# MetaFormer block: pair bias from raw x, normalised behind the product, with its table transposed on chip

**Profiler page.** The page is one execution under the profiler, slowest core; times in us unless marked ns, Lnnn a source line. Parts: engine busy times, 40 slices in busy tenths (PEclk is TensorE's granted clock), DMA queues, the critical chain, the costliest instruction groups (busy, mean ns, idle before and its releaser), DMA issues. The chain is left out here.

```text
span 3465.3 us, 129528 instructions
## 1 busy us (share of the span) xinstructions
PE 3369.7 (97%) x33796; PEld 2882.1 (83%) x33796; DVE 2949.4 (85%) x13540; ACT 3238.1 (93%) x9601; POOL 2957.3 (85%) x5348
## 2 busy tenths in 40 slices
PE   6879999999999999999999999999999999999997
PEld 2348888888888888888888888888888888888886
DVE  8968888888888888888888888888888888888885
ACT  7979999999999999999999999999999999999995
POOL 7857888888888888888888888888888888888887
PEclk9989999999999999999999999999999999999998
DMA  6520111101111111111111111111111111001110
GB/s 199 179 71 28 32 32 32 30 30 30 31 32 32 32 32 32 32 32 32 32 32 32 32 32 32 32 32 32 32 32 32 32 32 31 30 31 31 32 33 15
DMA packets 148515, 138.41 MB, mean 40 GB/s; under 512 B 14660, under 2 KB 147704, under 8 KB 148344
## 3 DMA queue, kind: packets, MB, share of 16 engines
q1 hardware_dynamic: 148472, 137.92, 13.0%
HBM read 103.26 MB, written 34.60 MB: 40 GB/s over the span
## 5 line engine op out<-in xcount | busy, mean ns | idle before, releaser
L741 ACT ACTIVATE prob<-prob,neg_max 128x256 f32<-128x256 f32 x2048 | 1022.9, 513 | 1.1 <-DVE neg_max L967 1.1
L967 DVE CUSTOM_DVE_ANT_0 prob<-bank,neg_bias 128x256 f32<-128x256 f32 x2048 | 779.6, 418 | 247.1 <-PE bank L532 244.6
L1054 DVE TENSOR_TENSOR Y<-bank,wt 128x384 f32<-128x384 f32 (+1 forms) x1536 | 735.6, 506 | 27.2 <-PE bank L470 14.2
L749 ACT ACTIVATE prob<-prob,rsum 128x256 f32<-128x256 f32 x1536 | 703.4, 513 | 0.0
L1235 POOL TENSOR_TENSOR Y<-Y 128x512 f32<-128x512 f32 x512 | 661.0, 1291 | 0.0
L758 ACT COPY pT<-bank 128x512 f32<-128x512 f32 x1024 | 526.0, 600 | 131.3 <-PE bank L547 129.5
L470 PE MATMUL bank<-we_hi,tt_hi 128*128 128x384 f32 (+1 forms) x1536 | 541.8, 353 | 1.1 <-ACT pT L758 1.0
L561 PE MATMUL bank<-pT,v_s 128*64 128x256 f32 x4096 | 501.7, 387 | 0.1
L470 PE MATMUL bank<-we_lo,tt_hi 128*128 128x384 f32 (+1 forms) x1536 | 491.9, 320 | 0.0
L470 PE MATMUL bank<-we_hi,tt_lo 128*128 128x384 f32 (+1 forms) x1536 | 491.0, 320 | 0.0
L741 ACT ACTIVATION_READ_ACCUMULATOR prob<-prob,neg_max 128x1 f32 x2048 | 417.1, 204 | 0.0
(11 more groups left out here) (130 smaller groups left out, 10354.1 us busy)
## 6 DMA issues: line engine op xcount, KB each, us to landing
xg<-in_x_dram SPq DMA_DIRECT2D x32, 1024.0 KB, 5.7
xin<-in_x_dram SPq DMA_DIRECT2D x256, 128.0 KB, 2.0
xres<-in_x_dram SPq DMA_DIRECT2D x256, 128.0 KB, 2.1
out_dram<-outb SPq DMA_DIRECT2D x256, 128.0 KB, 1.9
pair_bias<-pb SPq DMA_DIRECT2D x128, 8.0 KB
neg_bias<-pair_bias SPq DMA_DIRECT2D x1, 896.0 KB, 5.3
stage_e<-in_L_ffn_expert_w_dram SPq DMA_DIRECT2D x1, 512.0 KB, 7.1
mask_q<-in_L_conv_mask_dram SPq DMA_DIRECT2D x1, 256.0 KB, 2.9
```

The lines of the kernel that those rows point to most:

```text
L741: nc.scalar.activation(prob[:, (off - k) % 2, h, a], prob[:, (off - k) % 2, h, a], ACT.Exp, scale=-1.0, bias=neg_max[:, (off - k) % 2, h, ...
L749: last = nc.scalar.activation(prob[:, (off - k) % 2, h, a], prob[:, (off - k) % 2, h, a], ACT.Copy, scale=rsum[:, (off - k) % 2, h, a:a + 1])
L967: V.tensor_tensor_reduce(prob[:, (off - k) % 2, h, a], SC_BANK[h][:, a * L:(a + 1) * L], neg_bias[:, h, a], 1.0, 0.0, ALU.add, ALU.min, ne ...
L1054: V.tensor_tensor(Y[:, (off - k) % 2, t, first * D:(first + num) * D] .rearrange("p (e c) -> p e c", e=num), bank[:, 0:num * D].rearrange( ...
```

**Old kernel.**

| what | value |
|---|---|
| median of three runs | 3464.06 us |
| the profiled execution: its time, its span | 3467.12 us, 3465.3 us |
| PE, PEld busy | 3369.7 us (97%), 2882.1 us (83%) |
| DVE busy | 2949.4 us (85%) |
| ACT busy | 3238.1 us (93%) |
| POOL busy | 2957.3 us (85%) |
| DMA | 138.41 MB, mean 40 GB/s |
| last group of bias products ends (timeline) | about 219.8 us |
| loads of x by groups | 32 of 1024.0 KB, 5.7 us from issue to landing |
| loads of the bias table | 896.0 KB, 5.3 us; and one of the last four groups |

**Task.**

```python
x1 = _ln_c(x)                                  # eps 1e-6
# in the attention
x = _layernorm(x1, gamma, beta)                # eps 1e-5
q = x @ Wq * C ** (-0.5); k = x @ Wk; v = x @ Wv        # 4 heads of 64
dpa = einsum('nsqhc,nsvhc->nsqvh', k, q)
pair_bias = x @ Wb                             # (1, 256, 256, 4)
attention = softmax(dpa + 1e9 * (mask - 1) + pair_bias[:, None], axis=3)
out = einsum('nsqvh,nsvhc->nsqhc', attention, v) * sigmoid(x @ Wu + bu)
out = (out @ Wo + bo) * mask[..., None]
# behind it: x = x + out; t = x + top-2-of-8 experts(_ln_t(x))
```

**Modification.** The first pass transposes x as loaded. Wb is scaled by -gamma once (`wb2`), and one product with a matrix of ones gives the column sums of -gamma Wb and -beta Wb on all partitions (`c10`). The transposed tile is now the stationary operand, so the product comes out with tokens on partitions and four heads in columns. VectorE multiplies it with each token's reciprocal deviation, GpSimd adds the shift's part and writes to `pbt`, a table on chip by token, head and row. At the start of the second pass TensorE transposes the table in 16 tiles, and VectorE adds the rest and the mask. The stages become: statistics, transposes and products at m, the rest at m-1. VectorE and GpSimd wait for `c10` before the first group. The split of the expert weights moves from step 3 of the second pass to step 0, ahead of the table.

```diff
 # SyncE
-                    sp.dma_start(one(bias_rows, ...), pb[...])   # four a group
-            bias_of_groups(EARLY, GROUPS)
+                    till(sp, bn1_s, n[0] - 3)
 # TensorE
+            pe.wait_ge(wb2_s, 2)
+            nc.tensor.matmul(B[3][:, 0:2 * H], ones_p[:], wb2[:], start=True, stop=True).then_inc(c10_ready, 1)
-                if on[2]:
-                    for done in (xn1_dve, xn1_pool, xn1_act):
-                        till(pe, done, n[2])
+                if on[0]:
+                    till(pe, group_in[off], (j + 1) * 16)
...
-                        nc.tensor.matmul(B[off % 2][q * WB_COLS:(q + 1) * WB_COLS, :], wb[:], xt1[:, q],
-                                         start=True, stop=True).then_inc(pb_ready, 1)
+                        for k in range(2 * T):
+                            tile = 2 * T * q + k
+                            mm = nc.tensor.matmul(B[off % 2][:, tile * H:(tile + 1) * H],
+                                                  xt1[:, q, k * P:(k + 1) * P], wb2[:, 0:H], start=True, stop=True)
+                        mm.then_inc(pb_ready, 1)
...
+            def table_transposed():
+                pe.wait_ge(pbt_s, GROUPS)
+                for h in range(H):
+                    for a in range(2):
+                        for t in range(T):
+                            mm = transpose(B[4 + h][:, (a * T + t) * P:(a * T + t + 1) * P], pbt[:, t, h, a::2])
+                    mm.then_inc(bt_ready, 1)
+                pe.wait_ge(nb_s, H)
 # ScalarE
-                        for k in tiles:
-                            x_t, rstd, shift = group_tile(k, off, 1)
-                            last = nc.scalar.activation(x_t, x_t, ACT.Identity, bias=shift, scale=rstd)
...
-                            nc.scalar.activation(xt1[:, q], B[4 + q][:], ACT.Identity, bias=bet[:], scale=gam[:])\
-                                .then_inc(xt1_s, 1)
+                        nc.scalar.copy(xt1[:, q], B[4 + q][:]).then_inc(xt1_s, 1)
 # VectorE
-                    V.tensor_tensor(neg_bias[:, h], mask_neg[:], neg_bias[:, h], ALU.subtract).then_inc(nb_s, 1)
+                    dve.wait_ge(bt_ready, h + 1)
+                    V.scalar_tensor_tensor(neg_bias[:, h].rearrange("p a l -> p (a l)"), B[4 + h][:],
+                                           c10[:, H + h:H + h + 1], mask_neg[:].rearrange("p a l -> p (a l)"),
+                                           ALU.add, ALU.add).then_inc(nb_s, 1)
...
-                    for k in DVE_TILES:
-                        x_t, rstd, shift = group_tile(k, off, 1)
-                        last = V.tensor_scalar(x_t, x_t, rstd, shift, ALU.mult, ALU.add)
-                    last.then_inc(xn1_dve, 1)
+                    till(dve, pb_ready, PAIRS * n[1])
+                    till(dve, pbt_s, n[1] - 2)
+                    V.tensor_tensor(pbx[:, 1 - par], B[1 - par][:, 0:TILES * H].rearrange("p (r t h) -> p r t h", r=GR, t=T),
+                                    ln1[:, 1 - par, :, 0, :].unsqueeze(3).to_broadcast([P, GR, T, H]), ALU.mult)\
+                        .then_inc(pb_s, 1)
-                    V.tensor_copy(pb[:, 1 - par], B[1 - par][:]).then_inc(pb_s, 1)
+            dve.wait_ge(first_in, 16 * 4)
+            V.tensor_scalar(wb2[:, 0:H], wb[:], gam[:], -1.0, ALU.mult, ALU.mult).then_inc(wb2_s, 1)
+            V.tensor_scalar(wb2[:, H:2 * H], wb[:], bet[:], -1.0, ALU.mult, ALU.mult).then_inc(wb2_s, 1)
+            dve.wait_ge(c10_ready, 1)
+            V.tensor_copy(c10[:], B[3][:, 0:2 * H]).then_inc(c10_s, 1)
 # GpSimd
-                    for k in POOL_TILES:
-                        x_t, rstd, shift = group_tile(k, off, 1)
-                        last = Q.tensor_scalar(x_t, x_t, rstd, shift, ALU.mult, ALU.add)
-                    last.then_inc(xn1_pool, 1)
+                    Q.tensor_tensor(pby[:], ln1[:, 1 - par, :, 1, :].unsqueeze(3).to_broadcast(group),
+                                    c10[:, 0:H].unsqueeze(1).unsqueeze(1).to_broadcast(group), ALU.mult).then_inc(pby_s, 1)
+                    till(pool, pb_s, n[1])
+                    till(pool, pby_s, n[1])
+                    Q.tensor_tensor(pbt[:, :, :, bass.ds(GR * (n[1] - 1), GR)], pbx[:, 1 - par].rearrange("p r t h -> p t h r"),
+                                    pby[:].rearrange("p r t h -> p t h r"), ALU.add).then_inc(pbt_s, 1)
```

More of the change, by code:

```diff
@@ L46, in metaformer_kernel @@
     GROUPS = ROWS // GR
-    DVE_TILES, POOL_TILES, ACT_TILES = range(2), range(2, 8), range(8, TILES)
     SCALE = float(C) ** -0.5
@@ L66, in sems @@
             return [sem(f"{name}{k}") for k in range(n)]
-        bias_rows = nc.dram_tensor("pair_bias", (ROWS // 2, H, T * L), F32, kind="Internal").ap()
         psum = ctx.enter_context(nc.psum_tensor("bank", [P, 8, 512], F32))
@@ L105, in metaformer_kernel @@
         neg_half = sb("neg_half", [P, TILES])
-        WB_COLS = 32
-        wb = sb("wb", [P, WB_COLS])
+        wb = sb("wb", [P, H])
+        wb2 = sb("wb2", [P, 2 * H])
+        ones_p = sb("ones_p", [P, P])
+        c10 = sb("c10", [P, 2 * H])
         wo = sb("wo", [P, BLK, D])
@@ L131, in metaformer_kernel @@
         xt1 = sb("xt1", [P, PAIRS, 2 * L])
-        pb = sb("pb", [P, 2, 2 * L])
+        pbx = sb("pbx", [P, 2, GR, T, H])
+        pby = sb("pby", [P, GR, T, H])
+        pbt = sb("pbt", [P, T, H, ROWS])
         xin = sb("xin", [P, 4, T, D])
@@ L181, in metaformer_kernel @@
         lo_made = sem("lo_made")
-        bias_in = sem("bias_in")
         group_in = sems("group_in", 4)
@@ L190, in metaformer_kernel @@
         tab_s = sem("tab_s")
-        xn1_dve = sem("xn1_dve")
-        xn1_pool = sem("xn1_pool")
-        xn1_act = sem("xn1_act")
         xt1_ready = sem("xt1_ready")
@@ L197, in metaformer_kernel @@
         pb_s = sem("pb_s")
-        pb_moved = sems("pb_moved", 2)
+        pby_s = sem("pby_s")
+        pbt_s = sem("pbt_s")
+        wb2_s = sem("wb2_s")
+        c10_ready = sem("c10_ready")
+        c10_s = sem("c10_s")
+        bt_ready = sem("bt_ready")
         mt_ready = sem("mt_ready")
@@ L312, in stages1 @@
                     [4 * j + off + 1 - k for k in range(5)])
[L314 to L318, removed]
+        FIRST_SCORES = 0
         FIRST_LOGITS = 0
-        FIRST_TOKENS = 3
         FIRST_EXPERTS = 4
@@ L348, in _ @@
             sp.wait_ge(consts, 6)
-            for dst, src in ((ident[:], eye), (wb[:, 0:H], Wb),
+            for dst, src in ((ident[:], eye), (wb[:], Wb),
                              (gam[:], gamma.rearrange("(d a) -> d a", a=1)),
@@ L375, in rest @@
                 sp.dma_start(mask_q[:], mask.rearrange("a (p t) v -> p (a t) v", t=T)).then_inc(mask_in, 16)
[L377 to L385, removed]
             def step1(j, off, m):
@@ L432, in _ @@
             pe.wait_ge(first_in, 16 * 4)
+            pe.wait_ge(wb2_s, 2)
+            nc.tensor.matmul(B[3][:, 0:2 * H], ones_p[:], wb2[:], start=True, stop=True).then_inc(c10_ready, 1)
             def step1(j, off, m):
                 on, n = stages1(j, off, m)
-                if on[2]:
-                    for done in (xn1_dve, xn1_pool, xn1_act):
-                        till(pe, done, n[2])
+                if on[0]:
+                    till(pe, group_in[off], (j + 1) * 16)
                     for q in range(PAIRS):
-                        till(pe, xt1_s, PAIRS * n[2] - 2 * PAIRS + 1 + q)
+                        till(pe, xt1_s, PAIRS * n[0] - 2 * PAIRS + 1 + q)
                         for r in range(2):
@@ L444, in step1 @@
                                 mm = transpose(B[4 + q][:, (r * T + t) * P:(r * T + t + 1) * P],
-                                               xg[:, (off - 2) % 4, 2 * q + r, t])
+                                               xg[:, off, 2 * q + r, t])
                         mm.then_inc(xt1_ready, 1)
-                    till(pe, pb_s, n[2] - 2)
+                    till(pe, pb_s, n[0] - 2)
                     for q in range(PAIRS):
-                        till(pe, xt1_s, PAIRS * n[2] - PAIRS + 1 + q)
-                        nc.tensor.matmul(B[off % 2][q * WB_COLS:(q + 1) * WB_COLS, :], wb[:], xt1[:, q],
-                                         start=True, stop=True).then_inc(pb_ready, 1)
+                        till(pe, xt1_s, PAIRS * n[0] - PAIRS + 1 + q)
+                        for k in range(2 * T):
[3 more added lines that the diff above has]
+                        mm.then_inc(pb_ready, 1)
                 if m == 3:
@@ L599, in weighted_biases @@
                         .then_inc(wb_ready, 1)
+                if i == FIRST_SCORES:
+                    table_transposed()
                 if i == FIRST_OUTPUT:
@@ L681, in step1 @@
                 on, n = stages1(j, off, m)
[L682 to L685, removed]
-                        for k in tiles:
-                            x_t, rstd, shift = group_tile(k, off, 1)
-                            last = nc.scalar.activation(x_t, x_t, ACT.Identity, bias=shift, scale=rstd)
```

(49 more changed lines are left out.)

**Predicted.** A loop of GpSimd's power with VectorE was to bound a first-pass group at about 5.1 us, 5.15 taken. 3464 - 30 (groups) + 2 (start) - 4 (bridge) = 3432 us, range 3416 to 3462.

**After the run.** Slower: a run takes 2.4% more time than it did.

The kernel takes 3545.14 us, the median of four runs (3534.09 to 3560.19), against 3464.15 us before: 1.0235 of the time, interval 1.0194 to 1.0276. It is slower by about 2.3%, and its runs lie 26 us apart where those of before lie 4 us apart. The profiled execution, the fastest of the four, took 3534.09 us, with a span of 3532.3 us.

The account below looks back on a forecast made before the run.

Parts of the forecast that it names:

- What leaves VectorE and ScalarE: First pass, per group: VectorE sheds 0.83 and 0.66 us, gains about 0.2; ScalarE sheds half or more of its work.
- TensorE's sum at full clock: First pass, per group: 16 transposes, 2.0 us, plus 32 product instructions, 2.2 to 3.9 us: 4.2 to 5.9 us.
- full TensorE clock: First pass, steady part before the change: TensorE at full clock, VectorE busy 39.03 of 40 us.
- main term: First pass: 5.15 us a group in place of 6.1, 0.95 x 32 = 30 us saved.
- the strongest way to slower: First pass: TensorE's clock halves, about 7 us a group, 29 us more, 3491 us; chance of slower 0.14.
- The reason given for that way: First pass: short products leave the array idle enough to halve its clock, as at 0.50 in 224 to 232 us.
- The ends: Start: 2 us lost as VectorE waits for weights and a small product; bridge to second pass: 4 us saved.

**Why the prediction was wrong.**

The main cause of the slowdown is TensorE's clock in the first pass. The changed kernel, forecast at 3432 us, took 3545.14 us. With products of 128-column weights and four moving columns, two instructions for each fp32 product, the mean granted clock of the first pass was near 0.59 where it had been 1.00, and TensorE became the only bound: 9.1 us a group in the steady part in place of 6.1, and 70 us over the pass in the profiled execution. With 124 zero columns added to each product, and beside it only two small instructions at the start that make them, the clock went back to 1.00, a group took 5.32 us and the kernel 3427.51 us.

- **What leaves VectorE and ScalarE.** Forecast: VectorE falls from 6.1 to about 4.8 us a group, and a loop of GpSimd's power (2.90 us) with VectorE sets 5.1 us. Held, as a limit that the change never reached: with the products put back in their old form (which fills the bias table with values that do not belong there, and so shows the time alone) a group took 5.0 us and VectorE was busy 38.34 of 40 us. The multiply took 0.225 us, GpSimd's add 0.415 us, close to the 0.2 and 0.4 forecast.
- **TensorE's sum at full clock.** Forecast: 32 product instructions at 0.07 to 0.123 us, with transposes 4.2 to 5.9 us a group, and 5.15 us taken for the group. Held, for the full clock: 0.112 us each and 5.32 us a group with 128 columns. With half of the products left out and eight columns each, an instruction took 0.107 us where the clock was 1.00; an estimate from that for the changed kernel, with 16 transposes at 0.109 us, is 5.2 us a group at full clock. The Trainium skill, page "TensorE: Matmul & The Clock Gate", section "LDWEIGHTS (loading the stationary operand)", says that a weight load's time goes by its columns, about P / 1.2 ns for P columns; an estimate from that page for 128 columns is 107 ns. The spacing of these instructions, each with such a load, agrees within 5 ns at full clock. At the half clock it was 209 ns with four columns, about twice the page's figure, and there the measurement decides.
- **The step that failed: the clock.** The prediction took "full TensorE clock" from the kernel before and carried it over to a different mix of instructions. So its main term, 0.95 us saved in each of 32 groups, came out with the other sign: from its first transposes to its last products TensorE took 8.8 us a group in place of 6.3. The prediction named the halved clock as the strongest way to slower, but gave slower only 0.14 and priced it at 3491 us. That price was itself too low: it took 7 us a group at the half clock, while its own full-clock sum of 4.2 to 5.9 us, doubled, gives 8.4 to 11.8, and such a group measured 10.1 us (products 6.7 us, transposes 3.4 us). The mean of 9.1 us mixes those with groups in which the clock rose for the products.
- **The reason given for that way is not borne out.** It spoke of an array left idle and pointed to a stretch at 0.50 with TensorE busy 4.38 of 8 us. In the changed kernel TensorE was busy 40 of 40 us at 0.59; with half of the products left out 40 of 40 at 0.50; with the old products 27.23 of 40 at 0.97. So idle time between instructions was not the cause. Whether the array is idle inside the instructions cannot be read from the busy time: a product of four columns is recorded with 0.319 us on average, one of 128 columns, at full clock, with 0.275, and the records overlap. The same page of the Trainium skill, section "Part 1: The HAM clock gate (the "warmup" mystery)", says that the clock is set by how busy the engine has been recently. If busy is read as the profile's busy share, these rows do not agree: at a share of 40 of 40 us the clock was 0.50, 0.59 and, with 128 moving columns, 1.00.
- **The ends.** Forecast: 2 us lost at the start, 4 us won between the two passes. VectorE's first statistics began at 8.50 us in place of 6.19, and from the end of the last product to the end of the kernel it was 3242 us in place of 3245, so both sizes were about right. What the forecast did not count is that TensorE, once it is the bound, starts 10.6 us earlier (8.23 us in place of 18.87), since it no longer waits for the normalisation. That is why 32 groups at 2.5 us more each cost 70 us and not 81. It also helped the kernel with the zero columns to 3427.51 us: a group there took longer than the 5.15 us forecast, so its nearness to the forecast of 3432 us is in part luck.

Open: what moves the clock. It may follow the columns that stream, the results written to the banks, or the power of either; the widened products change all three together, and nothing was run to part them. The number of columns alone does not decide it: with half of the products left out, eight columns each, the clock was 0.50 from 60 to 140 us, lower than with twice the products of four columns, and 1.00 from 146 to 166 us in the same loop. Why it rises and falls within one loop is open too.

**What to carry to other kernels.**

Turning a product around so that data is the stationary operand can leave a handful of moving columns: price the weight loads at the half clock as well as at the full one. When TensorE is 100% busy, read the granted clock beside it before trusting the share; a changed mix of instructions does not inherit the clock of the old one. If a thin product can't be avoided, padding its moving operand is worth a try: 128 columns in place of four won 118 us here, while 32 columns gained 16 us, within the scatter of the runs. So is making fewer such products, where the result allows it.

**What the runs showed of the hardware.**

- TensorE can be busy 40 of 40 us and be granted half its clock for 80 us on end (0.50, half of the products left out), be busy 20 of 20 us with the same instructions at 1.00 a little later, and be busy 27.23 of 40 at 0.97 with four products of 512 columns a group.
- An fp32 product instruction with 128-column weights costs 0.112 us with 128 moving columns and 0.107 us with 8, both at full clock, and 0.20 to 0.21 us with 4 or 8 columns at half. The moving columns hardly count in its price; the half clock doubles it.
- Widening by zeros was enough: 4, 32 and 128 moving columns gave clocks of 0.59, 0.72 and 1.00 from 100 to 140 us, kernels of 3545, 3529 and 3428 us, and runs 26, 47 and 2.5 us apart. A scatter between runs of one kernel can be a hint at the clock, though the slowest run of the changed kernel does not fit (3560.19 us at a mean clock of 0.974, against 0.961 at 3534.09).
